# Two cross-attention layers on one core: stage loops replaced by one written-out order for each engine

**Trace summary.** One profiled execution on the slowest core, in us unless ns is written; L12 is line 12 of the kernel. 1 busy time (PEld: TensorE's weight loads), 2 busy tenths in 40 slices (PEclk: granted clock), 3 DMA queues, 4 the chain that ended last, 5 costly groups with the idle time before them and its releaser, 6 DMA issues.

```text
span 169.2 us, 3520 instructions
## 1 busy us (share of the span) xinstructions
PE 146.0 (86%) x1260; PEld 111.3 (66%) x1260; DVE 101.1 (60%) x243; ACT 98.6 (58%) x242; POOL 87.0 (51%) x146
## 2 busy tenths in 40 slices
PE   7599999999986888197998665957999999999993
PEld 6365678788754264074675544645787999888993
DVE  2435525897975343990589797795678521488221
ACT  2017977789769755735778667966967333344000
POOL 8935617468888952572431976799361634000000
PEclk9969999999999999759999999999999999999999
DMA  1995320202101200000000000000000010000001
GB/s 50 344 326 175 66 62 0 66 0 62 43 25 62 62 0 0 0 6 0 0 4 6 0 4 0 4 0 0 4 0 0 4 61 32 31 0 6 31 31 62
DMA packets 6786, 6.89 MB, mean 41 GB/s; under 512 B 1044, under 2 KB 6194, under 8 KB 6770
## 3 DMA queue, kind: packets, MB, share of 16 engines
q1 hardware_dynamic: 5808, 5.85, 11.1%
q10 hardware_dynamic: 674, 0.56, 1.0%
q0 software_dynamic: 288, 0.27, 0.9%
HBM read 5.62 MB, written 1.05 MB: 39 GB/s over the span
## 4 chain that ended last, share of the span: by engine, by line
PE 57%; POOL 17%; DVE 9%; issue 7%; DMA 4%; ACT 3%; ACTq 1%; POOLq 0%
PE psum L784 53%; DMA ys<-in_ctx_dram 4%; POOL probs L381 4%; POOL us L344 3%; POOL rstd L308 2%; PE psum L1019 2%; POOL wfc_lo L320 2%; POOL wpj_lo L320 1%; DVE smax L738 1%; POOL hidT_lo L372 1%; POOL rows L325 1%; POOL rows L389 1%; DVE psums L625 1%; DVE probs L749 1%; DVE xn L641 1%
## 5 line engine op out<-in xcount | busy, mean ns | idle before, releaser
L381 POOL TENSOR_TENSOR probs<-probs,pinv 128x512 f32<-128x512 f32 x16 | 16.5, 1055 | 9.7 <-DVE pinv L630 9.7
L344 POOL TENSOR_SCALAR us<-uext,rinv 128x128 f32<-128x128 f32 x32 | 12.4, 399 | 13.9 <-DVE rinv L604 13.3
L784 PE MATMUL psum<-wpj_hi,ff_hi 128*128 128x256 f32 x64 | 18.3, 287 | 0.0
L784 PE MATMUL psum<-wpj_hi,ff_lo 128*128 128x256 f32 x64 | 18.1, 283 | 0.0
L784 PE MATMUL psum<-wpj_lo,ff_hi 128*128 128x256 f32 x64 | 18.1, 283 | 0.0
L398 ACT ACTIVATE ys<-psum,vec 128x512 f32<-128x512 f32 x16 | 10.9, 687 | 9.3 <-PE psum L784 9.2
L683 DVE TENSOR_REDUCE nmax<-psum 128x2 f32<-128x512 f32 x16 | 10.3, 685 | 9.9 <-PE psum L784 9.9
L784 PE MATMUL psum<-att,us 128*128 128x256 f32 x64 | 15.2, 381 | 0.7 <-POOL us L344 0.7
L625 DVE TENSOR_REDUCE psums<-probs 128x8 f32<-128x512 f32 x16 | 10.6, 660 | 8.5 <-ACT probs L540 8.3
L443 ACT ACTIVATE att<-psum,nmax 128x256 f32<-128x256 f32 x32 | 14.7, 471 | 0.3 <-DVE nmax L683 0.2
L784 PE MATMUL psum<-hidT_hi,wfc_hi 128*128 128x512 f32 x32 | 13.2, 414 | 1.1 <-POOL hidT_lo L372 1.1
(11 more groups left out here) (115 smaller groups left out, 367.6 us busy)
## 6 DMA issues: line engine op xcount, KB each, us to landing
wstage<-in_L_xattn_fc_w_dram SPq DMA_DIRECT2D x4, 256.0 KB, 5.2
wstage<-in_L_xattn_proj_w_dram SPq DMA_DIRECT2D x4, 256.0 KB, 2.7
out_dram<-rows SPq DMA_DIRECT2D x8, 128.0 KB, 1.7
ys<-in_ctx_dram SPq DMA_DIRECT2D x1, 512.0 KB, 6.3
rows<-in_x_dram SPq DMA_DIRECT2D x1, 512.0 KB, 7.4
ys<-in_ctx_dram ACTq DMA_DIRECT2D x1, 384.0 KB, 7.0
rows<-in_x_dram SPq DMA_DIRECT2D x1, 384.0 KB, 5.8
wk<-in_L_xattn_k_w_dram SPq DMA_DIRECT2D x1, 256.0 KB, 6.7
```

Source lines behind the costliest of these rows:

```text
L344: pool.tensor_scalar(us[:, n % 2, e, j, :], uext[:, n % 2, j, e * C:e * C + P], rinv[:, n % 2, e, j:j + 1], 1.0, ALU.mult, ALU.mult).then_ ...
L381: pool.tensor_tensor(half, half, pinv[:, n % 2, k].unsqueeze(2).broadcast_to([P, H // 2, C]), ALU.mult).then_inc(S["probs_ready"], 1)
L784: return pe.matmul(dst, lhsT, rhs, start=start, stop=stop)
```

**Old kernel.**

| | before |
|---|---|
| median of 3 runs | 171.35 us (170.21 to 192.36) |
| the profiled execution | 171.03 us, of which 169.2 us are the span from first to last instruction |
| PE busy | 146.0 us (86%) |
| DVE, ACT, POOL busy | 101.1, 98.6, 87.0 us |
| TensorE's granted clock, mean | 0.968 of full speed |
| moved by DMA | 6.89 MB, 39 GB/s over the span |

**Task.**

```
# layer 0, per batch b (C = 64 channels, N = 256 columns)
energy    = (w_qk @ y)^T @ (w_qk @ x)            # 256 x 256
attention = softmax(energy, axis=-1)
attention = attention / (1e-7 + attention.sum(axis=1))
x         = x + relu(w_t @ (x - (w_v @ x + b_v) @ attention) + b_t)
# layer 1 (16 heads of 16 columns)
q, k, v = layer_norm(x) @ q_w + q_b, ctx @ k_w + k_b, ctx @ v_w + v_b
hidden  = softmax(q k^T / 4, masked) v @ cproj_w + cproj_b + x
out     = hidden + gelu(layer_norm(hidden) @ fc_w + fc_b) @ proj_w + proj_b   # inner width 1024
```

**Patch.** The step loop and its tables are gone. Every operation is a small helper with its own waits, and each of PE, ACT, DVE and POOL has one list of calls that names pair and half. PE's list also holds the waits that protect a PSUM bank, since fills, queries, `fc` and `project` now have a bank each from a table and no longer share bank 7. Layer 0 and layer 1 have separate buffers for statistics; `gx` and `uext` count apart; two pairs' probabilities are in flight by halves of eight heads. The number of matmuls, activations, vector and POOL operations and transfers does not change, and SP's list does not either.

```diff
-        stats = sb("stats", [P, 2, 6])
+        stats = {k: sb(k + "_stats_t", [P, 2, 6]) for k in ("x1", "hid")}
...
-        PROJ0, ENERGY, MIX, WTX, TURN, FILL = 0, 1, 3, 5, 6, 7
-        MLP_BANKS = [4, 5, 4, 5]
+        PROJ0, ENERGY, MIX, WTX, TURN = 0, 1, 3, 5, 6
+        PROBST, HEADS, HIDDEN = 4, 6, 7
...
-        FILL_A = {-1: 0, 1: 3, 2: 5, 4: 6, 6: 7, AT + 2: 11}
+        CTX_BANK, KEYS_BANK = [7, 6, 7, 5], [4, 7, 7, 7]
+        VALUES_BANK, QUERIES_BANK = [7, 6, 7, 4], [0, 7, 7, 5]
+        FC_BANK = [5, 2, 1, 3, 7, 0, 2, 5, 3, 0, 7, 5, 3, 1, 5, 3]
+        PROJECT_BANK = [2, 3, 5, 1, 4, 0, 5, 0]
...
+            scale_u(0, 0); scale_u(0, 1); load_biases(); scale_u(1, 0); scale_u(1, 1); scale_u(2, 0)
+            scale_u(2, 1); residual(0); low_part(0); scale_u(3, 0); scale_u(3, 1); residual(1)
...
+            def probs_turned(n, k):
+                wait(act, "probs_turned", 2 * n + k + 1)
+                wait(act, "heads_made", n)
+                half = prT[:, k * HP // 2:(k + 1) * HP // 2, :]
+                act.copy(half.rearrange("p a t -> p (a t)"), bank(PROBST + k)).then_inc(S["probst_ready"], 1)
...
             def rowsum_inv(n, e):
                 wait(dve, "energy_exp", 2 * (2 * n + e + 1))
-                wait(dve, "scaled_u", 4 * (n - 1))
+                wait(dve, "scaled_u", 4 * (n - 2) + 2 * e + 2)
...
+            def scores_shifted(n, i):
+                wait(dve, "scores_max", n + 1)
+
+                wait(dve, "probs_turned", 2 * (n - 2) + i + 1)
...
             def inverse_of_sum(n, i):
                 wait(dve, "probs_sum", 2 * n + i + 1)
-                wait(dve, "probs_ready", 2 * (n - 1))
+                wait(dve, "probs_ready", 2 * (n - 2) + i + 1)
...
+            pe.wait_ge(bv_ready, 1)
+            mm(psum[:, SETUP_WTBV, 0:P], bv_cols[:], wtT[:]).then_inc(wtbv_made, 1)
...
+            def fc(k):
+                h, i = k // M, k % M
+                wait(pe, "hid_lo", NH * (h + 1))
+                if k == 0:
+                    wait(pe, "part_lo", WPARTS // 2)
...
+            proj(0); turn_ctx(0, 0); energy(0, 0); energy(0, 1); wait(pe, "u_ready", 1); proj(1); wtx(0)
+            turn_ctx(0, 1); wait(pe, "energy_exp", 2); energy(1, 0); wait(pe, "u_ready", 2); proj(2)
```

More of the change, by code:

```diff
@@ new lines, in heads_bias, with hidden_normed @@
+            def heads_bias(n):
+                wait(act, "heads_made", n + 1)
+                wait(act, "attn_made", n)
+                for g in range(G):
+                    identity(hdT[:, g, :], psum[:, HEADS, g * P:(g + 1) * P], col(V_B + g), 1.0, "heads_ready")
+            def hidden_normed(n):
+                wait(act, "hid_shift", n + 1)
+                wait(act, "hid_turned", n - 1)
+                act.activation(hn[:, n % 2, :], rows[:, n, :], ACT.Identity, bias=shift[:, n % 2, :],
+                               scale=rstd["hid"][:, n % 2, :]).then_inc(S["hid_normed"], 1)
@@ L608, in mix_normed @@
                 wait(dve, "colsum_inv", n + 1)
+                wait(dve, "relu_in", n)
                 for e in range(2):
@@ new lines, in project @@
+            def project(n):
+                h, i = n // NH, n % NH
+                if n == 0:
+                    wait(pe, "part_lo", WPARTS)
+                for m in range(M):
+                    if i == 0:
+                        wait(pe, "ff_lo", M * h + m + 1)
+                    for a, b in ((0, 0), (0, 1), (1, 0)):
+                        ins = mm(halfbank(PROJECT_BANK[n], 0), ff[a][:, m, i * P:(i + 1) * P], wpj[b][:, m, :],
+                                 m == 0 and a + b == 0, m == M - 1 and (a, b) == (1, 0))
+                ins.then_inc(S["mlp_made"], 1)
```

897 lines of the change are left out of this document (385 added, 512 removed).

**Outcome.** The edit saved 7.0% of the run time.

The changed kernel takes 158.94 us (median of 4 runs, 158.18 to 159.4), the kernel before beside it 172.35 us; the ratio is 0.930 with a 95% interval of 0.922 to 0.938. The profiled execution took 158.95 us for a span of 157.2. The forecast was 159.5, in a range of 152.5 to 167.

The account below looks back on a forecast made before the run. PE was taken to bound the MLP, and engines waiting in turn the 66 us before. Marks 58.0 + 39.1 + 5.5 + 55.0 give a span of 157.6, plus 1.83 is 159.5 us; range 152.5 to 167.

Parts of the forecast that it names:

- The hand-over: Between layer 0 and attention: the first row maximum on DVE comes at 58.0 us instead of 68.27, a gain of 10.3.
- Rival C: Attention's engines wait for latency under any order and half pieces cost PE 3 us; time about 169 to 171, chance 0.08.
- The end of layer 0: Start to the end of pair 7's energies: 50.0 us, against 50.05 before, with pairs taken at 4.7 us each.
- POOL, with its weight parts and biases, is the slowest of the three: Layer 0 before the change: POOL's pairs start 5.68 us apart, against 4.4 a pair for DVE and 4.3 for PE.
- The energy pieces: PE in late layer 0: each half of a pair's energies, made alone, takes 0.9 us, or 0.54 by another reading; six make 5.4.
- wtbv and the weight parts: Layer 0's small matmul delay is hidden behind ctx transpositions, else up to 1 us; attention's late weight loads cost nothing.
- Attention: First row maximum to statistics of pair 3's hidden state: 36.1 us of work plus 3.0 of hand-overs, 39.1; gain 12.9.
- From mv to fc: Pair 3's hidden-state statistics to the first fc: 5.5 us, where pair 3 took 6.2 before.
- The last stage: First fc to the end, bound by PE: 55.0 us against 53.05, with 1.0 for cproj(5) and 1.0 for less cover.
- A: Whole kernel: lists fit better, without six waits, pieces at 0.54, fc way 4.7, last stage 54.0; time 152.4, chance 0.15.
- B: Only the hand-over is won; layer 0 pairs cost 5.2, attention keeps 41.7, the MLP pays 2 more; time 166.7, chance 0.2.
- D: Layer 0: PE idles at every pair and its clock falls, so pairs 0 to 3 run slower; time 175, chance 0.07.

**Why the prediction was right, and where its steps were not.**

- **The hand-over** was right in place and nearly in size: 58.75 for 58.0. That the first scores decide is shown by putting them back (7.4 us, or 6.2 with part of PE's wait covered): 6.3 us of PE's work stood ahead of them, in a stretch where PE is full, and now lies in one where DVE is. Rival C, that the order is not the limit, falls with it.
- **The end of layer 0** came out near (50.43 for 50.0), but its reasons did not hold. "POOL, with its weight parts and biases, is the slowest of the three" is the step that failed: with POOL's old load the time is 0.5 us longer, with POOL relieved in the kernel before it is the same. The mistake was to read a chain's share for POOL as POOL's own limit, where its blocks began with a wait for DVE, and to put PE's full 9.27 of 9.27 us down to records that lie over one another. Pairs follow at 4.4 us (energies of pairs 1 and 5 at 14.98 and 32.48), so even the 4.7 was a little long. By the waits it is PE that sets them: from 7.95 to 57 us no wait of PE is over 0.2 us, the prediction's own 4.3 us of PE's work for a pair nearly gives the 4.4, and DVE, with the same 4.4 of work, is busy for only 29.25 of the stage's 43.24 us. The stage kept its length because two changes to PE's work nearly cancel: the first half's values (3.5 us) went out of it, and the energies of four pairs cost 1.03 us more each.
- **The energy pieces**: 1.05 us each, not 0.9 and far from 0.54. Six pieces are 0.9 us more than the sum had; from pair 5's energies to the mark it took 17.95 us for 17.0. The 1.07 for a pair's two, against 1.05 for one, shows that the two run at the same time; that agrees with the Trainium skill (TensorEngine Tiling (Array Packing), Key Properties), by which tiles of fewer rows work in parallel. Whether the 0.15 over mix's four records is a drain, no run separates. Parting pairs 1, 5 and 6 cost 1.4 us in all.
- **wtbv and the weight parts** at nothing: right in the time. POOL waits 0.4 us in all for a high part, and no long wait of DVE is one for a load. The small matmul's place makes 0.3 us at pair 0's energies and no difference in the time; the transpositions of ctx were not the cover that the prediction named, since PE does not wait ahead of those energies.
- **Attention** took 36.30 us for 39.1. The step that failed is "six hand-overs between DVE and PE at 0.5": DVE is busy for 34.19 of the 36.30, so all its waits make 2.1, and the PE work that stands between (keys, queries, values) covers the rest. That the other terms came out is partly luck: from one `smax` to the next it took 4.7, 6.5, 6.0, 7.0, 4.0 and 5.4 us, where the sum had 4.3, 4.6, 5.9, 7.9, 4.4 and 6.0. The free banks are a condition of it: through one bank the same order takes 3.5 us longer in the profiled executions, 2.8 of them here (44.72 for 41.94 from the first `smax` to the first fc). What else made 36.30 us of the 41.70 of the kernel before, where the granted clock was 0.92, no run separates.
- **From mv to fc** 5.64 for 5.5: right.
- **The last stage** took 56.51 for 55.0. Of the 3.46 us over the kernel before, 2.66 are PE's work and 0.80 its idle time, where the sum had 1.0 for each. The work was mis-sized: behind the first fc lie not only cproj(5) but also a second pair's transpositions of probabilities (16 records for 8, about 0.9 us); what the rest of the 2.66 is stays open. The idle time was near in size and its place was missed: it comes from the slower split. `ff_lo` takes 879 ns in the mean, against 692 before, because the new order puts POOL's additions and products beside it. Taking five additions away makes the stage 1.0 us shorter; the rest was not tried.
- **The rivals.** A had most of what it said of attention's waits, and was wrong on the pieces and on both stretches behind attention (5.64 and 56.51 for its 4.7 and 54.0); B was wrong on attention, and right that the MLP pays more (1.5 of its 2); D did not come, since from 7.95 us to 57 no wait of PE is over 0.2 us, and the granted clock of that stretch is 1.00.

So the total was nearer than its parts, by luck: against the sum, layer 0 and the hand-over took 0.75 us more, attention 2.8 less, the way to fc 0.14 more and the last stage 1.51 more, together 0.4 less.
